# Halves at the layer boundaries, an RMS norm from the known variance, and another order of work in the first heads

## The edit

`ready` takes a half t, and `x_added` counts two per layer: each layer increments it when a half of x is added, and the norm's mean of a half waits for that half alone. The last experts' matmuls report each half of their sums. `rms1` becomes `NormOfNormed`: with v the variance, the mean of y*y is v/(v+eps), from Exp(-Ln(v+eps)) and a product. In the first context head (j = 0) the keys are normalised and the row maxima taken before the second scan; GpSimd squares the queries before it feeds the next state, and waits for the norm's output before its first feed. The gains are multiplied after the norm. The series of the second scan is spread over 10 turns, where it was 12. The sums of the first scan are waited for on the queue that loads for the second scan.

```diff
 Norm.tensor_mean
-        self.ready(pe)
         if self.weight is None:
             for t in range(NH):
+                self.ready(pe, t)
...
 Norm.scalar
-            act.activation(c.bank[2 + t][:, :], c.squares[:, 0, half(t)], ACT.Exp, scale=-0.5).then_inc(self.rstd_ready, 1)
+            if self.second is None:
...
+            else:
+                act.activation(c.squares[:, 1, half(t)], c.squares[:, 0, half(t)], ACT.Exp,
+                               scale=-0.5).then_inc(self.rstd_ready, 1)
+                act.activation(c.squares[:, 0, half(t)], c.squares[:, 0, half(t)], ACT.Exp,
+                               scale=-1.0).then_inc(self.second.inverse_ready, 1)
 Norm.vector_end
+                if self.second is not None:
+                    self.second.vector_mean(dve, t)
+class NormOfNormed:
+    def vector_mean(self, dve, t):
+        c = self.c
+        dve.wait_ge(self.inverse_ready, t + 1)
+        dve.tensor_tensor(c.bank[2 + t][:, :], c.bank[2 + t][:, :], c.squares[:, 0, half(t)],
+                          ALU.mult).then_inc(self.mean_ready, 1)
+    def scalar(self, act):
+        c = self.c
+        for t in range(NH):
+            act.wait_ge(self.mean_ready, t + 1 + self.past["mean_ready"])
+            act.activation(c.squares[:, 0, half(t)], c.bank[2 + t][:, :], ACT.Ln, bias=self.eps).then_inc(self.ln_ready, 1)
+            act.wait_ge(self.ln_ready, t + 1 + self.past["ln_ready"])
+            act.activation(c.bank[2 + t][:, :], c.squares[:, 0, half(t)], ACT.Exp, scale=-0.5).then_inc(self.rstd_ready, 1)
+    def vector(self, dve):
...
 KeyNormedHeads.scalar
+            if j == 1:
+                self.guest.decay_step(act, 1, 1)
...
-                for e in range(2):
+                for e in range(1 if j == 0 else 2):
                     self.guest.decay_step(act, j + 1, e)
 KeyNormedHeads.vector
                 guest.weigh_step(dve, j, 0)
+                if j == 0:
+                    normalise(0)
+                    for b in range(BATCH):
+                        row_max(0, b)
                 guest.scan_step(dve, j, 1)
 KeyNormedHeads.gpsimd
         split(0)
+        self.ready(pool)
...
-            if j + 1 < guest.STATES:
+            if 0 < j < guest.STATES - 1:
                 guest.feed_step(pool, j + 1, 0)
...
+            if j == 0:
+                guest.feed_step(pool, 1, 0)
             guest.sum_step(pool, j, 0)
 ContextHeads.vector
+        self.norm.vector(dve, between=self.scan.vector_begin)
+        self.parts.vector(dve)
         dve.wait_ge(self.loaded, 32)
         dve.tensor_tensor(self.gain[:, :], self.gains[:, 0:1], self.gains[:, 1:2], ALU.mult).then_inc(self.gain_ready, 1)
-        self.norm.vector(dve, between=self.scan.vector_begin)
-        self.parts.vector(dve)
 Experts.tensor
-            mm.then_inc(self.down_done, 1)
+                if last or t == NH - 1:
+                    mm.then_inc(self.down_done, 1)
 Experts.vector
-        dve.wait_ge(self.down_done, self.chunks + self.past["down_done"])
         for t in range(NH):
+            dve.wait_ge(self.down_done, self.chunks + t + self.past["down_done"])
             for f in range(DC):
                 to = c.x[:, f, half(t)]
-                dve.tensor_tensor(to, to, c.bank[4 + 2 * t + f][:, :], ALU.add).then_inc(self.added, 1)
-        dve.wait_ge(self.added, 4 + self.past["added"])
-        dve.sem_inc(self.x_added, 1)
+                ins = dve.tensor_tensor(to, to, c.bank[4 + 2 * t + f][:, :], ALU.add)
+            ins.then_inc(self.x_added, 1)
 CausalLayer.scalar
-        self.norm.scalar(act)
-        self.heads.scalar_first(act)
+        self.norm.scalar(act, self.heads.scalar_first)
         self.rms1.scalar(act)
 NF4FFN.vector
-                self.scan.vector_series(dve, range(series * (n - 1) // (2 * self.CH), series * n // (2 * self.CH)))
+                turns = 2 * (self.CH - 1)
+                if n <= turns:
+                    self.scan.vector_series(dve, range(series * (n - 1) // turns, series * n // turns))
 bass_cross_attention_ffn_stack
-                    eng.wait_ge(x_added, n)
+                    eng.wait_ge(x_added, NH * (n - 1) + t + 1)
```

More of the change, by code:

```diff
@@ L106, in __init__ @@
         self.c, self.src, self.dst, self.eps, self.ready, self.weight = core, src, dst, eps, ready, weight
-        self.table = table
+        self.table, self.second = table, None
         centre = 0 if weight is not None else NH
@@ L140, in scalar @@
             act.preload_act_table_set("natural_log_exp_and_others")
-        self.ready(act)
         for t in range(NH):
@@ L144, in scalar @@
                 act.wait_ge(self.centred_ready, t + 1 + self.past["centred_ready"])
+            else:
+                self.ready(act, t)
             act.activation(c.squares[:, :, half(t)], (c.centred if self.weight is None else self.src)[:, :, half(t)],
@@ L152, in scalar @@
             act.wait_ge(self.ln_ready, t + 1 + self.past["ln_ready"])
-            act.activation(c.bank[2 + t][:, :], c.squares[:, 0, half(t)], ACT.Exp, scale=-0.5).then_inc(self.rstd_ready, 1)
+            if self.second is None:
+                act.activation(c.bank[2 + t][:, :], c.squares[:, 0, half(t)], ACT.Exp,
+                               scale=-0.5).then_inc(self.rstd_ready, 1)
+            else:
+                act.activation(c.squares[:, 1, half(t)], c.squares[:, 0, half(t)], ACT.Exp,
+                               scale=-0.5).then_inc(self.rstd_ready, 1)
+                act.activation(c.squares[:, 0, half(t)], c.squares[:, 0, half(t)], ACT.Exp,
+                               scale=-1.0).then_inc(self.second.inverse_ready, 1)
     def vector(self, dve, between=None):
@@ L163, in vector_centre @@
         c = self.c
-        self.ready(dve)
         if self.weight is None:
@@ L173, in vector_end @@
         for t in range(NH):
-            rstd = c.bank[2 + t]
+            rstd = c.bank[2 + t] if self.second is None else c.squares[:, 1, half(t)]
             dve.wait_ge(self.rstd_ready, t + 1 + self.past["rstd_ready"])
@@ L184, in vector_end, with wait, __init__ @@
                 last.then_inc(self.done, 1)
-    def wait(self, eng):
-        eng.wait_ge(self.done, NH + self.past["done"])
+    def wait(self, eng, t=NH - 1):
+        eng.wait_ge(self.done, t + 1 + self.past["done"])
+class NormOfNormed:
+    def __init__(self, core, src, dst, eps, weight, loaded):
+        self.c, self.src, self.dst, self.eps, self.weight, self.loaded = core, src, dst, eps, weight, loaded
+        self.inverse_ready = core.sem("norm_inverse_ready")
+        (self.mean_ready, self.ln_ready, self.rstd_ready, self.done), self.past = core.signals(
+            "norm", mean_ready=NH, ln_ready=NH, rstd_ready=NH, done=NH)
+    def vector_mean(self, dve, t):
[11 more added lines that the diff above has]
+    def vector(self, dve):
+        c = self.c
+        dve.wait_ge(self.loaded, 16)
+        for t in range(NH):
+            dve.wait_ge(self.rstd_ready, t + 1 + self.past["rstd_ready"])
+            for k in range(DC):
+                last = dve.scalar_tensor_tensor(
+                    out=self.dst[:, k, half(t)], in0=self.src[:, k, half(t)], scalar=self.weight[:, k:k + 1],
+                    in1=c.bank[2 + t][:, :], op0=ALU.mult, op1=ALU.mult)
+            last.then_inc(self.done, 1)
 class ContextAttention:
@@ L212, in __init__ @@
             "heads", w0_loaded=32, proj_ready=4, q_copied=2, k_copied=2, scores_ready=4, max_ready=4, exp_ready=8,
-            rsum_ready=4, probs_ready=8, turned=4, turned_copied=4, mixed=4, added=4)
+            rsum_ready=4, probs_ready=8, turned=4, turned_copied=4, mixed=4, added=2)
     def sync_load(self, sp):
@@ L253, in mix @@
             if b:
-                pe.wait_ge(self.updated, b)
+                pe.wait_ge(self.updated if b % 2 else self.x_added, (b + 1) // 2)
             for m in range(2):
@@ L346, in add @@
             dve.tensor_tensor(xs, xs, c.bank[7][:, :].rearrange("p (m l) -> p m l", m=2),
-                              ALU.add).then_inc(self.updated, 1)
+                              ALU.add).then_inc(self.updated if b % 2 == 0 else self.x_added, 1)
         row_max(0)
@@ L364, in vector @@
         add(3)
-        dve.wait_ge(self.updated, BATCH)
-        dve.sem_inc(self.x_added, 1)
     def gpsimd(self, pool):
@@ L628, in __init__ @@
         self.scan = scan
-        (self.turned, self.gate_ready, self.gated, self.added), self.past = c.signals(
-            "gate", turned=BATCH, gate_ready=BATCH, gated=BATCH, added=BATCH)
+        (self.turned, self.gate_ready, self.gated), self.past = c.signals(
+            "gate", turned=BATCH, gate_ready=BATCH, gated=BATCH)
         self.gate = c.squares
@@ L664, in vector @@
             dve.wait_ge(self.gated, b + 1 + self.past["gated"])
-            dve.tensor_tensor(c.x[:, :, at], c.x[:, :, at], self.gate[:, :, at], ALU.add).then_inc(self.added, 1)
-        dve.wait_ge(self.added, BATCH + self.past["added"])
```

(65 more changed lines are left out.)

## What the kernel has to compute

```python
x = x + _L0_xattn_ref(_layernorm(x), ctx, ...)    # softmax attention
x = x + _L0_ffn_ref(_layernorm(x), ...)           # NF4 weights
x = x + _L1_xattn_ref(_layernorm(x), ctx, ...)    # 16 heads, normed queries and keys
x = x + _L1_ffn_ref(_layernorm(x), ...)           # 16 experts and a shared one
x = x + _L2_xattn_ref(ctx, _layernorm(x), ...)    # state-space scan, gated by the second argument
x = x + _L2_ffn_ref(_layernorm(x), ...)           # rmsnorm, 16 causal heads, rmsnorm, experts
x = x + _L3_xattn_ref(ctx, _layernorm(x), ...)    # scan again
x = x + _L3_ffn_ref(_layernorm(x), ...)           # ternary weights
```

## The kernel as it stood

| what | before |
|---|---|
| median of 3 runs (lowest to highest) | 1363.57 us (1362.38 to 1365.44) |
| the profiled execution's own time | 1365.47 us |
| its span in the trace | 1363.6 us |
| busy: TensorE, VectorE, ScalarE, GpSimd | 1214.7, 919.8, 761.3, 537.6 us |
| TensorE busy and granted clock, 187 to 526 us (context heads) | 328.33 of 339 us, 0.98 |
| the same, 155 to 187 us (their entry) | 17.25 of 32 us, 0.72 |
| the same, 672 to 694 us (gate of the first scan) | 12.11 of 22 us, 0.79 |
| the same, 694 to 719 us (norms before the causal heads) | 15.52 of 25 us, 0.84 |
| the same, 774 to 1047 us (causal heads) | 265.00 of 273 us, 0.99 |
| one Ln or Exp of 128x512 on ScalarE | 0.69 or 0.60 us |

### Its profile

One profiled execution on the slowest core, in us unless ns is written; L12 is line 12 of the kernel. 1 busy time (PEld: TensorE's weight loads), 2 busy tenths in 40 slices (PEclk: granted clock), 3 DMA queues, 4 the chain that ended last, 5 costly groups with the idle time before them and its releaser, 6 DMA issues.

```text
span 1363.6 us, 15971 instructions
## 1 busy us (share of the span) xinstructions
PE 1214.7 (89%) x5433; PEld 884.6 (65%) x5437; DVE 919.8 (67%) x1140; ACT 761.3 (56%) x1654; POOL 537.6 (39%) x380
## 2 busy tenths in 40 slices
PE   7898569999999997889667899999998899999867
PEld 3445257777777773467426678777775688888535
DVE  3769688999999972259647777877773543333447
ACT  3453457888888872543256566666662433433256
POOL 1205453645545421058225344344430355565200
PEclk9999778999999998789879999999998799999979
DMA  2000335455454431043033564565541243444000
GB/s 103 4 5 0 100 76 133 101 131 127 102 127 123 109 62 45 4 120 101 3 115 81 136 147 114 127 155 128 117 104 24 86 136 108 117 119 114 20 0 32
DMA packets 45222, 121.27 MB, mean 89 GB/s; under 512 B 7408, under 2 KB 13184, under 8 KB 44771
## 3 DMA queue, kind: packets, MB, share of 16 engines
q1 hardware_dynamic: 35939, 86.86, 21.8%
q0 software_dynamic: 9216, 33.56, 13.4%
HBM read 85.33 MB, written 1.50 MB: 64 GB/s over the span
## 4 chain that ended last, share of the span: by engine, by line
PE 61%; DVE 22%; ACT 6%; issue 5%; DMA 4%; POOL 2%; SPq 0%; DVEq 0%; POOLq 0%; ACTq 0%
PE bank L1671 12%; PE bank L1688 6%; PE bank L1210 5%; PE bank L1277 4%; DVE arena L599 4%; PE bank L799 4%; DVE arena L592 3%; DVE arena L998 3%; PE bank L1223 3%; PE bank L133 3%; PE bank L461 2%; DVE centred L1044 2%; PE bank L1265 2%; PE bank L1237 2%; PE bank L2128 2%
## 5 line engine op out<-in xcount | busy, mean ns | idle before, releaser
L585 POOL TENSOR_TENSOR arena<-arena 128x1024 f32<-128x1024 f32 x64 | 164.0, 2563 | 217.3 <-DVE arena L592 172.2
L592 DVE TENSOR_TENSOR_SCAN arena<-arena 128x1024 f32<-128x1024 f32 x64 | 154.9, 2420 | 14.3 <-DMA arena<-arena 10.7
L599 DVE TENSOR_TENSOR arena<-arena 128x1024 f32<-128x1024 f32 x64 | 157.1, 2455 | 0.1
L1869 POOL TENSOR_TENSOR arena<-arena 128x512 f32<-128x512 f32 x68 | 95.1, 1404 | 61.8 <-DVE arena L1816 50.7
L1671 PE MATMUL bank<-h_high,w_high 128*128 128x512 f32 x272 | 107.8, 396 | 1.9 <-ACT arena L513 0.8
L1801 DVE TENSOR_TENSOR hidden_low<-arena,hidden_high 128x512 fp32r<-128x512 f32 x68 | 55.6, 853 | 77.0 <-ACT hidden_high L1738 76.8
L1671 PE MATMUL bank<-h_low,w_high 128*128 128x512 f32 x272 | 107.2, 394 | 0.0
L1671 PE MATMUL bank<-h_high,w_low 128*128 128x512 f32 x272 | 107.1, 394 | 0.0
L1816 DVE TENSOR_TENSOR arena<-arena,bank 128x512 f32<-128x512 f32 x68 | 46.0, 685 | 74.3 <-PE bank L1671 56.6
L1837 POOL TENSOR_TENSOR w_low<-arena,w_high 128x512 fp32r<-128x512 f32 x34 | 51.5, 1514 | 111.7 <-ACT w_high L1718 111.2
L915 ACT ACTIVATE arena<-bank,arena 128x256 f32<-128x256 f32 x128 | 70.3, 567 | 26.0 <-DVE arena L1003 25.9
(11 more groups left out here) (283 smaller groups left out, 3376.3 us busy)
## 6 DMA issues: line engine op xcount, KB each, us to landing
arena<-s_bc_dram SPq DMA_DIRECT2D x32, 1024.0 KB, 7.0
y<-arena POOLq DMA_DIRECT2D x32, 512.0 KB, 6.1
arena<-arena POOLq DMA_DIRECT2D x32, 512.0 KB, 5.8
arena<-in_l2e_w_dram SPq DMA_DIRECT2D x25, 256.0 KB, 3.6
arena<-in_l_w_dram SPq DMA_DIRECT2D x16, 384.0 KB, 3.1
arena<-l2e_share_dram SPq DMA_DIRECT2D x20, 256.0 KB, 4.0
arena<-l1e_share_dram SPq DMA_DIRECT2D x18, 256.0 KB, 4.1
arena<-in_l_qk_dram SPq DMA_DIRECT2D x16, 256.0 KB, 9.3
```

The source lines that it names most:

```text
L585: pool.tensor_tensor(self.fed[e][:, :], self.du[:, e, :], self.bc[n % 2][:, 0, :], ALU.mult).then_inc(self.fed_ready, 1)
L592: dve.tensor_tensor_scan(self.state[e][:, :], self.decay[e][:, :, :].rearrange("p b l -> p (b l)"), self.fed[e][:, :], 0.0, ALU.mult, ALU. ...
L599: eng.tensor_tensor(self.state[e][:, :], self.state[e][:, :], self.bc[n % 2][:, 1, :], ALU.mult).then_inc(self.weighed_ready, 1)
L1869: pool.tensor_tensor(self.hidden[:, t, :], self.gated[:, t, :], self.row_share[s][:, half(t)], ALU.mult).then_inc(self.hidden_ready, 1)
```

## Forecast, written ahead of the run

Between its long head and expert loops TensorE waits in turn for VectorE and ScalarE; handover cuts of 4.6 + 2.7 + 5 + 5 + 2.9 + 3 = 23.2 us, some 1.3 lost to lower clocks, give 1341.7 us, range 1334 to 1351.

## Timing with the edit

Run time went down by 1.4%.

| what | before | changed |
|---|---|---|
| median of the runs beside each other (lowest to highest) | 1362.97 us (1356.14 to 1365.44) | 1342.92 us (1341.12 to 1345.92) |
| the profiled execution's own time | 1365.47 us | 1341.19 us |
| its span | 1363.6 us | 1339.1 us |

The ratio is 0.9857 (95% interval 0.9837 to 0.9878): 20 us less. The same changed kernel, run again beside the experiments, gave 1344.40 us against 1363.16 us, ratio 0.9872 (0.9851 to 0.9893). The span of the two profiled executions differs by 24.5 us, since the one before is at the upper end of its runs and the one after at the lower end of its own.

What follows compares the result with a forecast made beforehand.

Steps and rivals of the forecast that it cites:

- the first context heads: Entry of the context heads: 2 us from VectorE not waiting for the token load, 3 us from normalising keys before the second scan.
- lower clocks: Whole kernel: some 1.3 us of the summed 23.2 us gain lost because clocks are lower.
- The first experts' end: End of the first experts: first two adds run under the last matmuls, mean follows without pause at higher clock; 4.6 us.
- After the gate: After the second scan: mean of half 0 can start when two of four batches are added, 2.7 us sooner.
- The RMS norm from the known variance: RMS norm, 706.90 to 713.5 us: two squares and eight matmuls go, one Exp and product per half come; net 5 us.
- The last handover: Last handover of x by halves: gains 2.9 us of a 5.76 us mean.
- two smaller ones: Handovers before the second RMS norm and before the third scan's gate: worth 1.5 us each, by half of such adds.
- spreading the second scan's series over fewer turns: Series of the second scan: new spread costs VectorE one step early and frees it late; no gain.
- nothing after the context heads: After the first context heads: the load of the convolution weights stays the limit, so no gain.
- a worse phase in each later context head: 15 following context heads: worse phase of VectorE and GpSimd, 2 us more each, 30 in all, 1372 us; chance of slower 0.02.

## Afterwards

### Why the prediction was right in sum, and where a step failed

The forecast was 1341.7 us, and the kernel took 1342.92 us, 1344.40 when run again. The main cause is the handover of x by halves: with every norm, the experts' adds and the second RMS norm waiting for both halves again, and the rest of the change left in, the kernel took 1355.61 us, so the halves carry 10.6 to 12.7 us of the 17 to 20. The new RMS norm carries most of what is left: alone, in the kernel before, it saved 5.7 us (3.7 to 7.9).

That the sum came so close is partly luck. The forecast was a gain of 21.9 us, with 5 us from the first context heads, of which little or nothing came; against that, 1.3 us set aside for lower clocks were not lost, and the terms of the gate, the RMS norm and the end came out up to 1.8, 0.7 and 0.9 us larger than forecast.

- *The first experts' end, 4.6 us by adds under the last matmuls and a mean without a pause at the higher clock.* This held. From the start of the last matmul to that of the gate's last add: 21.6 us before, 16.9 and 17.1 in the two traces of the changed kernel, 21.7 with the whole handover (both halves waited for) put back. The mean's eight matmuls take 3.59 us; with the whole handover they wait 2.57 us and take 5.40.
- *After the gate 2.7 us, as the mean of the first half starts when half of the adds are done.* Too small. The mean starts 2.7 us sooner and, behind 1.64 us of idling and not 3.53, ran at the higher clock in one profile of two (1.98 us a half, against 3.80 for the first half before; in the other, behind 0.90 us, eight matmuls took 5.76). From the gate's last add to the first scan of the causal heads: 20.1 and 21.2 us, with the whole handover 24.6: 3.4 to 4.5 us.
- *The RMS norm from the known variance, without squares and eight matmuls, net 5 us.* The size held within its interval: 5.7 us. The route is shown only in part. In the trace with that norm alone, 2.0 us are there by the first scan: the split of h into a high and a low part, next in line, took 4.43 us for the low part and not 2.43, as GpSimd's feeds of the scan, no longer over by then, ran beside it. The rest falls into the start-up of the causal heads, a stretch that takes 51.6 to 55.7 us from run to run; what belongs to the norm there stays open.
- *The first context heads, 5 us: 2 for a load no longer waited for, 3 for normalising the keys ahead of the second scan, which brings the first scores forward.* The 3 us are the step that failed. The 2 us were there at first: the first scan started 18.1 us after the last add before the heads, 20.0 before, and 17.9 with only the old order of work put back. The scores came, counted from that add, 8.8 us sooner than before (28.9 us and 37.7; 35.7 with the old order back). But one step on, at the reciprocals of head 0's softmax sums, the new order was no longer ahead: 44.6 and 43.1 us after that add, against 43.9 with the old order back, and 46.7 before. VectorE now runs the second and the third scan ahead of them, and ScalarE's division waits 4.51 us. Next, the sum behind the second scan goes out at 194.37 us, not at 183.54 as with the old order back, and the fourth scan waits for it 3.46 us: it starts 50.1 and 48.5 us after that add, with the old order back 47.5. From the add before the heads to their last add it took 377.1 and 376.4 us, 374.3 with the old order back, and 378.5 and 376.5 in two kernels without the entry's changes (the one before, and that one with the new RMS norm alone). The ratio with the old order back was 0.9873 against 0.9857 and 0.9872. The forecast named the second scan's sums as a cost and set it too low, and it left out the scans that now stand ahead of the reciprocal; together they took back all that the earlier scores gave. How much each took stays open.
- *The last handover, 2.9 us, and 1.5 each for two smaller ones, before the second RMS norm and before the last gate.* These held. Near the end, from the gate's last add to the last split of h: 15.4 us before, 12.7 and 11.6 changed, 16.1 with the whole handover. From the causal heads' last add to the split of h behind the second RMS norm: 10.0 us before, 8.5 and 8.6 changed, 9.9 with the whole handover. From the second experts' last add to the next gate's last add: 19.1 us before, 16.3 and 18.0 changed, 20.1 with the whole handover. There the mean's eight matmuls took 3.70 us behind 0.91 us of idling in one profile and 5.40 behind 2.50 in the other, so the size of this term differed from run to run.
- *Nothing from spreading the second scan's series over fewer turns, and nothing after the context heads, where a load stays the limit.* From the NF4 layer's first split of h to its last add it takes 78.0 us in both traces with the old spread, and 78.1 to 79.7 us in six with the new one: nothing, or a cost of at most 1.7 us. From the context heads' last add to the next layer's split of h it takes 21.9 and 21.0 us in the two traces of kernels without the entry's changes, and 20.3 to 21.4 in six with them: little or nothing. No run changed the spread or this load alone.
- *1.3 us lost to lower clocks.* Not borne out: mean granted clocks of the profiles are 0.948 before and 0.950 after.

The way to a slower kernel that the forecast named, a worse phase in each later context head, did not come: the heads follow one another at 20.9 us before and after.

Of the clock the trace of the changed kernel shows two levels in the experts' last sums, in a stretch of unbroken work that began after 4.96 us of idling: the granted clock is 0.50 from 664.6 to 668.6 us, where matmuls of one kind start 0.43 us apart, and 1.00 from 668.6 us on, where they start 0.23 us apart. The Trainium skill, page "TensorE: Matmul & The Clock Gate", Part 1 on the HAM clock gate, gives 0.427 and 0.216 us for 512 columns at its two levels, 1.2 and 2.4 GHz, and says that the moment of the switch varies between runs. This case's traces agree with the two figures within 0.02 us. They agree with the variation too: behind the gate, in two runs whose code is the same there, the mean's eight matmuls took twice 1.98 us after 0.99 us of idling, and 5.84 us after 1.04 us.

### What to carry to other kernels

Where layers follow one another through a norm, let the first half go as soon as it is summed. A pause there cost twice in this kernel: its own time (2.57 us behind the experts with the whole handover) and a slower mean behind it (5.40 us against 3.59). Bringing one result forward by putting other work of the same engine behind it pays only if nobody waits for that other work; follow its consumers one round further, to a wait that ends last, before counting the gain, and look at what the next step of the result brought forward now stands behind: here the earlier scores met two scans on VectorE before their reciprocal. A term taken from the chain of waits is safest where the next operation in line is checked for what will now run beside it.

### What was not expected of the hardware

VectorE's split of h took 3.42 us beside a feed of GpSimd where it takes 1.22 alone. Twelve splits, from the view of that tile in the changed kernel (duration in ns, lowest, median, highest):

```profile
L735 DVE TENSOR_TENSOR h_low<-h,h_high x12: 1211/1218/3417, 69.2 to 1300.3; 128x1024 fp32r<-128x1024 f32 x12
```

The one of 3.417 us began at 700.32, under a feed of GpSimd that ended at 702.65, and ended 1.09 us after it, a little under the time of a free one. In all six traces with the new RMS norm the split beside the feed took 3.20 to 3.42 us; in the two with the old norm, where the feeds were over, 1.22. The Trainium skill, page "SBUF — State Buffer", section on its two separate sides, says that VectorE reading two SBUF inputs and GpSimd hold a shared pair of ports in turn, whole instructions long. These rows agree with that.
